# First projections with two groups in flight and the weight folding behind them; six score products and the shift stacked as 51 rows of one tile in the first attention

### Which function is being tuned?

```python
# block 1: attention, 16 heads of 8
q, k, v = split(layernorm(x) @ qkv_w.T)          # 128 columns each
q, k = l2norm(q), l2norm(k)                      # over all 128 columns
s = einsum('bhnd,bhkd->bhnk', q / sqrt(8), k / sqrt(8)) / temperature
x = x + (softmax(s) @ v) @ proj_w.T + proj_b
# block 2: six nodes, each an 8-head attention (heads of 16) over edge projections
q = ew[c, 0] * (nodes[in_q] @ We[eq] + be[eq])   # k and v alike
o = mha(q, k, v, Wq[c], Wk[c], Wv[c], Wo[c]); nodes[c] = act_w[c] * o + q
x = x + layernorm(nodes[5])
# block 3: a selective scan; block 4: block 2 again
```

### Which lines change?

`fold_weights` is gone as a phase: its matmuls and scalings stand at the end of `project_first`, its loads ahead of the groups' stores, and its plain scalings on GpSimd. `project_first` is unrolled, has two of most buffers and of the q/k banks, loads x in eight pieces, and takes v out of PSUM on ScalarE instead of VectorE; q and k are turned in 8 transposes of 128 columns instead of 16 of 64. It uses the class `RowNorm` of the later phases (the same instructions as `Norm`, two buffers each). In the first attention the parts are stacked without padding: 6 x 8 rows and 3 rows of shift, with one matmul a head in place of two; the rounds read 32 rows instead of 64. The node attentions keep their form.

```diff
+ONE_TILE = 6 * D1 + 3
-def fold_weights(nc, banks, wraw, scal, bias, wf_dram):
...
 # project_first: buffers and banks
-        turn_bank = (5, 6, 7, 0)
+        xn, xT = two("xn", [P, 4, C]), two("xT", [P, HALF])
+        qkn = two("qkn", [P, 4, 2, C])
+        vt = two("vt", [P, 2, 4, H, 2 * DH])
+        heads = two("heads", [P, 2, HALF])
...
+        qk_bank, v_bank, x_bank, turn_bank = ((1, 2), (7, 0)), 3, 4, (5, 6)
+        fold_bank, sum_bank = (4, 3, 1, 2, 7, 0), 4
 # sync
+                load_x(0)
+                sp.dma_start(wt[:, :], wqkv).then_inc(w_loaded, 16)
+                load_x(1)
+                sp.dma_start(trow[:, :], temp_rows).then_inc(loaded, 16)
+                sp.dma_start(pb[:, :], proj_b).then_inc(loaded, 16)
+                for j in range(2, NG):
+                    load_x(j)
+                sp.dma_start(sc[:, :, :], scal).then_inc(raw_loaded, 16)
+                sp.dma_start(be[:, :, :], bias).then_inc(raw_loaded, 16)
                 for c in range(NODES):
-                    sp.dma_start(raw[:, c, :], wraw[c]).then_inc(loaded, 16)
+                    sp.dma_start(raw[:, c, :], wraw[c]).then_inc(raw_loaded, 16)
+                for j in range(NG):
...
                 sp.wait_ge(cbias_out, 1)
+                sp.dma_start(wf_dram.rearrange("c p n -> p c n"), wf[:, :, :]).then_inc(wf_stored, 16)
 # tensor
                 def project(j):
                     pe.wait_ge(xT_copied, j + 1)
-                    wait(pe, qkn_ready, j)
-                    for t in range(4):
-                        for m in range(3):
-                            mm = nc.tensor.matmul(banks[:, 1 + m, t * C:(t + 1) * C], xT[:, t * P:(t + 1) * P],
+                    wait(pe, qkn_ready, j - 1)
+                    wait(pe, v_out, j)
+                    for m in range(3):
+                        out = v_bank if m == 2 else qk_bank[j % 2][m]
+                        for t in range(4):
+                            mm = nc.tensor.matmul(banks[:, out, t * C:(t + 1) * C], xT[j % 2][:, t * P:(t + 1) * P],
                                                   wt[:, m * C:(m + 1) * C], start=True, stop=True)
                     mm.then_inc(qkv_done, 1)
...
+                for j in range(NG):
+                    turn_x(j)
+                    if j > 1:
+                        turn_heads(j - 2)
+                    project(j)
+                turn_heads(NG - 2)
+                pe.wait_ge(raw_loaded, 16 * (NODES + 2))
+                pe.wait_ge(xT_copied, NG)
+                fold(0)
+                pe.wait_ge(v_out, NG)
+                fold(1)
+                fold(2)
+                fold(3)
+                turn_heads(NG - 1)
+                fold(4)
+                fold(5)
...
 # vector
+                for j in range(NG):
+                    normalise(j)
+                    if j + 1 < NG:
+                        variance(j + 1)
+                    if j > 0:
+                        scale_heads(j - 1)
+                scale_heads(NG - 1)
+                dve.wait_ge(raw_loaded, 16 * (NODES + 2))
+                for c in range(NODES):
+                    fold(c)
...
 # scalar
+                for j in range(NG):
+                    copy_turned(j)
+                    if j + 1 < NG:
+                        ln.root(nc, act, j + 1)
+                    if j > 0:
+                        norms(j - 1)
+                        take_v(j - 1)
+                    if j > 1:
+                        take_heads(j - 2)
...
 # gpsimd
+                for k in range(2):
+                    nc.gpsimd.memset(vt[k][:, :, :, :, 0:DH], 0.0).then_inc(const, 1)
+                    nc.gpsimd.memset(vt[k][:, :, :, :, DH:2 * DH], 1.0).then_inc(const, 1)
...
 # attention
+        head_rows = DH if ffn else D1
+        main_rows = 4 * head_rows
+        shift_row = SHIFT_ROW if ffn else 6 * D1
...
-            rows = slice(64 * b, 64 * b + KMAIN)
+            rows = slice(64 * b, 64 * b + main_rows)
...
+        def pe_score_at_once(p, out, g, kb, i, b):
+            rows, at = slice(64 * b, 64 * b + ONE_TILE), 4 * b + (g // 2) * 2 + i
+            return nc.tensor.matmul(out[:, b, :], ks[p][rows, at, kb * P:(kb + 1) * P],
+                                    qs[p][rows, at, (g % 2) * HALF:(g % 2 + 1) * HALF], start=True, stop=True)
...
-                    pe_score(p, out, g, kb, i, 0, True)
-                    pe_unit_round(pe, u, p, kind, step, i, 1)
-                    pe_score(p, out, g, kb, i, 0, False)
-                    pe_score(p, out, g, kb, i, 1, True)
-                    pe_unit_round(pe, u, p, kind, step, i, 0)
-                    pe_score(p, out, g, kb, i, 1, False).then_inc(s.b_filled, 1)
+                    if ffn:
+                        # the six lines above, unchanged
+                    else:
+                        pe_score_at_once(p, out, g, kb, i, 0)
+                        pe_unit_round(pe, u, p, kind, step, i, 1)
+                        pe_score_at_once(p, out, g, kb, i, 1).then_inc(s.b_filled, 1)
+                        pe_unit_round(pe, u, p, kind, step, i, 0)
...
         def stack_row(eng, p, parts, stack, part_of, j, b, stacked):
-            row, at, step = 64 * b + PART_ROW[j], 4 * (b if j < 4 else 1 - b), PART_STEP[j]
-            eng.dma_start(stack[p][row:row + step * (DH - 1) + 1:step, at:at + 4, :], parts[64 * b:64 * b + 64, part_of[j], :]
+            row, at, step = 64 * b + PART_ROW[j], 4 * b if j < 4 else rest_at(b), PART_STEP[j]
+            if j >= 4 and not ffn:
+                row += main_rows
+            eng.dma_start(stack[p][row:row + step * (head_rows - 1) + 1:step, at:at + 4, :],
+                          parts[64 * b:64 * b + 4 * head_rows, part_of[j], :]
                           ).then_inc(stacked, 16)
```

More of the change, by code:

```diff
@@ L97, in release, with project_first @@
             self.nc.all_engine_barrier()
-def fold_weights(nc, banks, wraw, scal, bias, wf_dram):
+def project_first(nc, banks, xres, ident, x_dram, wqkv, temp_rows, proj_b, qk_dram, v_dram, wraw, scal, bias, wf_dram):
     with ExitStack() as ctx:
-        ph = Phase(nc, ctx, "fold")
+        ph = Phase(nc, ctx, "proj")
+        two = lambda n, shape: [ph.sb(f"{n}{k}", shape) for k in range(2)]
+        wt = ph.sb("wt", [P, 3 * C])
+        trow, tinv, tscale = (ph.sb(n, [P, 1]) for n in ("trow", "tinv", "tscale"))
+        pb = ph.sb("pb", [P, C])
+        xn, xT = two("xn", [P, 4, C]), two("xT", [P, HALF])
+        square = ph.sb("square", [P, 8, C])
+        sumsq, norm, norm_g, rnorm = (two(n, [P, 8]) for n in ("sumsq", "norm", "norm_g", "rnorm"))
+        qkn = two("qkn", [P, 4, 2, C])
+        vt = two("vt", [P, 2, 4, H, 2 * DH])
+        heads = two("heads", [P, 2, HALF])
         raw = ph.sb("raw", [P, NODES, 8 * P])
@@ L108, in fold_weights, with x_rows @@
         wf = ph.sb("wf", [P, NODES, WF_N])
[L109 to L112, removed]
+        bv, bq = ph.sb("bv", [P, NODES]), ph.sb("bq", [P, NODES])
+        ln = RowNorm(ph, "ln", 1e-5)
+        x_loaded = [ph.sem(f"x_loaded{j}") for j in range(NG)]
+        stored, v_stored = ([ph.sem(f"{n}{k}") for k in range(2)] for n in ("stored", "v_stored"))
+        (w_loaded, loaded, const, tinv_ready, temp, x_normed, xT_done, xT_copied, qkv_done, v_out, sumsq_ready, norm_ready,
+         norm_guarded, rnorm_ready, qkn_ready, turned, heads_ready, biased, raw_loaded, prepared, folded, vbias, cbias,
+         cbias_out, wf_stored) = (ph.sem(n) for n in (
+             "w_loaded", "loaded", "const", "tinv_ready", "temp", "x_normed", "xT_done", "xT_copied", "qkv_done", "v_out",
+             "sumsq_ready", "norm_ready", "norm_guarded", "rnorm_ready", "qkn_ready", "turned", "heads_ready", "biased",
+             "raw_loaded", "prepared", "folded", "vbias", "cbias", "cbias_out", "wf_stored"))
+        qk_bank, v_bank, x_bank, turn_bank = ((1, 2), (7, 0)), 3, 4, (5, 6)
+        fold_bank, sum_bank = (4, 3, 1, 2, 7, 0), 4
+        def x_rows(j):
+            return xres[:, 4 * j:4 * j + 4, :]
         with nc.Block() as block:
@@ L115, in _, with load_x @@
             def _(sp):
-                for c in range(NODES):
-                    sp.dma_start(raw[:, c, :], wraw[c]).then_inc(loaded, 16)
-                sp.dma_start(sc[:, :, :], scal).then_inc(loaded, 16)
-                sp.dma_start(be[:, :, :], bias).then_inc(loaded, 16)
-                sp.wait_ge(cbias_out, 1)
-                sp.dma_start(wf_dram.rearrange("c p n -> p c n"), wf[:, :, :]).then_inc(stored, 16)
-                sp.wait_ge(stored, 16)
+                def load_x(j):
+                    sp.dma_start(x_rows(j), x_dram.rearrange("(t p) d -> p t d", p=P)[:, 4 * j:4 * j + 4, :]
+                                 ).then_inc(x_loaded[j], 16)
@@ new lines, in _ @@
+                for j in range(NG):
+                    at = j % 2
+                    sp.wait_ge(v_out, j + 1)
+                    for hg in range(2):
```

(188 more changed lines are left out.)

132 lines of the change are left out of this document (3 added, 129 removed).

### What does the profiler show before the change?

The page is one execution under the profiler, slowest core; times in us unless marked ns, Lnnn a source line. Parts: engine busy times, 40 slices in busy tenths (PEclk is TensorE's granted clock), DMA queues, the critical chain, the costliest instruction groups (busy, mean ns, idle before and its releaser), DMA issues. The chain is left out here.

```text
span 6103.6 us, 105513 instructions
## 1 busy us (share of the span) xinstructions
PE 5638.2 (92%) x40004; PEld 1742.0 (29%) x40004; DVE 5129.5 (84%) x8768; ACT 4329.1 (71%) x5084; POOL 1444.1 (24%) x1659
## 2 busy tenths in 40 slices
PE   5799987999999999999996775999999999999996
PEld 4122222222222222222222332222222222222221
DVE  4899966888888888888875996888888888888885
ACT  2477774777777777777774554677777777777774
POOL 0122201212212212212204985212212212212211
PEclk8799997999999999999997997899999999999998
DMA  3222203222222122122112333222222122122121
GB/s 125 80 77 77 66 23 98 66 83 93 64 84 93 63 86 93 61 88 93 62 45 67 123 121 104 69 84 93 63 86 93 62 87 93 62 87 90 63 77 51
DMA packets 275289, 487.07 MB, mean 80 GB/s; under 512 B 82004, under 2 KB 103636, under 8 KB 273764
## 3 DMA queue, kind: packets, MB, share of 16 engines
q1 hardware_dynamic: 272868, 477.24, 24.6%
q10 hardware_dynamic: 1920, 3.15, 0.2%
HBM read 219.29 MB, written 48.91 MB: 44 GB/s over the span
## 5 line engine op out<-in xcount | busy, mean ns | idle before, releaser
L896 DVE TENSOR_REDUCE ffn_half_max<-banks 128x1 f32<-128x512 f32 x6144 | 3795.6, 679 | 545.4 <-PE banks L605 517.4
L735 ACT ACTIVATE ffn_probs<-banks 128x1024 f32<-128x1024 f32 x3072 | 2977.1, 1021 | 696.7 <-PE banks L622 675.1
L622 PE MATMUL banks<-ffn_q_stack,ffn_k_stack 64*128 64x512 bf16 (+1 forms) x12288 | 2434.8, 379 | 31.1 <-ACT ffn_probs L735 4.1
L605 PE MATMUL banks<-ffn_k_stack,ffn_q_stack 64*128 64x512 bf16 x6144 | 2154.8, 386 | 32.7 <-DMA ffn_q_stack<-ffn_q_parts 26.7
L634 PE MATMUL banks<-ffn_probs,ffn_v 128*32 128x512 f32 x12288 | 1635.6, 605 | 0.0
L622 PEld LDWEIGHTS banks<-ffn_q_stack,ffn_k_stack 64*128 64x128 bf16 (+1 forms) x12288 | 728.1, 94 | 1537.6 <-ACT ffn_probs L735 1044.3
L605 PEld LDWEIGHTS banks<-ffn_k_stack,ffn_q_stack 64*128 64x128 bf16 x6144 | 571.0, 94 | 900.7 <-DVE ffn_half_max L896 686.8
L867 POOL CAST ffn_max_parts<-ffn_negmax 128x16 bf16<-128x16 f32 x192 | 37.9, 198 | 2827.2 <-DVE ffn_negmax L901 2827.2
L896 DVE TENSOR_REDUCE first_half_max<-banks 128x1 f32<-128x512 f32 x1024 | 631.9, 679 | 43.9 <-PE banks L605 41.7
L735 ACT ACTIVATE first_probs<-banks 128x1024 f32<-128x1024 f32 x512 | 497.7, 1021 | 130.3 <-PE banks L622 127.9
L622 PE MATMUL banks<-first_q_stack,first_k_stack 64*128 64x512 bf16 (+1 forms) x2048 | 402.8, 380 | 10.0 <-ACT first_probs L735 3.6
(11 more groups left out here) (224 smaller groups left out, 3733.2 us busy)
## 6 DMA issues: line engine op xcount, KB each, us to landing
ffn_k_stack<-ffn_k_parts SPq DMA_DIRECT2D x576, 128.0 KB, 2.6
ffn_q_stack<-ffn_q_parts SPq DMA_DIRECT2D x560, 128.0 KB, 2.4
scan_c_dma<-scan_bc SPq DMA_DIRECT2D x64, 512.0 KB, 3.8
ffn_xk<-node_values SPq DMA_DIRECT2D x48, 512.0 KB, 4.6
ffn_xq<-node_values SPq DMA_DIRECT2D x48, 512.0 KB, 5.6
ffn_xv<-node_values SPq DMA_DIRECT2D x48, 512.0 KB, 7.2
ffn_oT<-ffn_ctx_sb SPq DMA_DIRECT2D x768, 32.0 KB, 2.0
ffn_xr<-node_values SPq DMA_DIRECT2D x48, 512.0 KB, 4.3
```

The costliest lines, as they stand in the source:

```text
L605: nc.tensor.matmul(a_bank(key), qs[pa][rows, 4 * b + pair, qb * P:(qb + 1) * P], ks[pa][rows, 4 * b + pair, half * HALF:(half + 1) * HALF] ...
L622: return nc.tensor.matmul(out[:, b, :], ks[p][rows, at, kb * P:(kb + 1) * P], qs[p][rows, at, (g % 2) * HALF:(g % 2 + 1) * HALF], start=ma ...
L735: nc.scalar.activation(probs[:, at:at + 2, :], b_banks(key), ACT.Exp).then_inc(s.b_taken, 1)
L896: nc.vector.tensor_reduce(half_max[:, g % 2, r % 2, (r % 8) // 2, b, r // 8:r // 8 + 1], a_bank(key), AX.X, ALU.max, negate=True).then_inc ...
```

### How fast was the old version?

| what | value |
|---|---|
| median of 3 runs | 6106.34 us (6105.9 to 6107.55) |
| the profiled execution's own time | 6105.6 us |
| span of that execution | 6103.6 us |
| busy share of the span, PE / DVE / ACT / POOL | 92% / 84% / 71% / 24% |
| matrix work of the folding, in the timeline | from 13.92 to 33.50 us |
| `project_first`, first DMA to last DMA issued | 41.61 to 156.95 us |
| first attention, first DMA issued | 160.12 us |
| first and last row-maximum reduction of the first attention | 184.5 and 862.4 us |
| those reductions | 1024, 679 ns mean, 631.9 us busy, 43.9 us idle before them |
| exponentials of the first attention | 512, 1021 ns mean, 497.7 us busy |
| a step of the first attention, at 400 to 405 us | 2.50 us; its paired matmuls start every 0.22 us, its value products take 1.0 us |

### What was expected?

The prediction took waits to bound the kernel until 160 us and VectorE's reductions to 860 us. Minus 40 for the earlier attention, minus 15 and 5 within it, plus 8 for the clock gave minus 52: 6054 us, range 6030 to 6078.

### What happened to the run time?

The edit cost 5.5% of the run time.

| | before | after |
|---|---|---|
| median of 3 runs | 6106.34 us | 6463.39 us (6389.21 to 6471.53) |
| ratio after to before | | 1.0548, 95% interval 1.0429 to 1.0667 |
| profiled execution: its time / its span | 6105.6 / 6103.6 us | 6471.5 / 6469.7 us |
| first reduction of the first attention starts at | 184.5 us | 124.4 us |
| last one starts at | 862.4 us | 1228.3 us |

The spans divide cleanly. The first attention starts its reductions 60.1 us earlier; its 1024 reductions stretch over 1103.9 us instead of 677.9, plus 426.0; the rest of the program differs by 0.2 us. The sum, -60.1 + 426.0 + 0.2, is the 366.1 us between the spans.

A forecast was written before the change was run, and what follows sets the result against it.

The forecast's parts named there:

- a group would take 9.8 to 10.2 us: Projection before the first attention: two groups in flight, with v's copy behind the norms, instead of 10.85 us a group.
- minus 40: Start of the first attention: near 120 us instead of 160, from the faster projection and moved folding.
- the 15 us for what follows: After the last projection, ending at about 88 us: folding, the bias sums, the store and a barrier, 15 us.
- a step loses a third of its score and round slots: First attention, TensorE: fewer matmuls a step, expected to return half of VectorE's 30.4 us of waits, 15 us.
- The way to end slower: First attention: 32-row rounds and 51-row products don't run side by side, 2.76 us a step, 6133 us; slower 0.03.
- I took off 8 us: Clock in the first attention: a TensorE with gaps may be granted 0.95 and not 1.00, costing 8 us.
- 15 from fewer waits of VectorE: First attention: half of VectorE's 30.4 us of waits for TensorE back, as ScalarE's maximum copies stay in the ring.
- 5 from transfers and the tail: First attention: smaller stacking transfers and the last unit's tail, which VectorE doesn't pace, may give 5 us.

### Why was the prediction wrong?

The forecast was 6054 us, 52 us faster; the kernel took 6463.4 us, 357 us slower. The main cause is that the rounds (the matmuls whose scores VectorE reduces to the row maximum), cut from 64 to 32 rows, no longer run beside the score products, which have 51 rows. With the rounds at 33 rows and nothing else changed but a wait for the stacks, the kernel takes 6040.9 us; at 48 rows it takes 6034.0 us. The other way round, the new projection with the old attention took 6041.5 us, and with its rounds cut from 64 to 32 rows and nothing else changed it took 6529.4 us.

**The projection.** I predicted that a group would take 9.8 to 10.2 us, since the copy of v stands behind the norms and holds the next projection, and that the first attention would begin near 120 us, minus 40. The mechanism was right: the copy of v released seven of the eight groups. They started 9.14 us apart on average (8.42 to 9.99), the last one's matmuls ended at 80.8 us where I expected 88, and the attention began at 103.3 us, minus 57. The working also had a gap: 88 us and the 15 us for what follows make 103 and not 120. That 103 is what was measured is luck, as the tail took 22.5 us and the groups 7 us less than expected. The new projection with the old attention took 6041.5 us, 61 us less than before in the same comparison.

**The score products.** The step that failed was "a step loses a third of its score and round slots". It counted pairs, from six to four in a step, and took for granted that the remaining eight matmuls would still pair. They did not, although neighbours still lie on disjoint rows (0 to 50 beside 64 to 95). The time that a step needs on TensorE rose instead of falling: 8 x 0.32 + 1.0 = 3.56 us by the spacing, 3.54 measured, against 2.50 before, when VectorE was the limit. In the old trace products of 64 and of 35 rows and rounds of 64 rows all pair with one another, and in the runs 51 rows paired with 33 and with 48 but not with 32. What fits all of this is that a matmul takes a tile of 32 rows or a taller one by its row count, with 33 to 64 rows on one height, and that only tiles of one height run side by side; this is inferred from the pairs. The Trainium skill, in TensorEngine Tiling (Array Packing), section Tiling Modes, under Key Properties, says that changing the tiling mode, not just the tile, drains TensorE. By that rule every matmul of the new step waits for the one before it. The trace agrees: 0.32 us between unlike heights and 0.22 between like ones. The difference is about the 0.09 us of a weight load. In the new step the load starts at most 0.01 us ahead of its matmul (901.08 and 901.09 us), so it isn't hidden; that it makes up the whole difference was not tested.

**What the old trace could have told.** The value products are a third form (128 rows, 32 columns), and before the change they started 0.32 us behind the last score pair (403.24 behind 402.92 us), not 0.22. The price of a change of form stood in the profile. The new order puts it in front of each of eight matmuls.

**The way to end slower.** I did name that the 32-row rounds and 51-row products might not run side by side, and gave it 3%. It was priced at 0.22 us a matmul, a step of 2.76 us and 6133 us. The term was too small in two ways: the right spacing is 0.32 us, and the clock, below, was not in it. Between the first exponential and the last reduction there are 243 steps (256 less the 13 that the rounds run ahead). With the longer ones at the ends of units a step took (862.4 - 216.3) / 243 = 2.66 us before, and after, at full clock, (1228.3 - 619) / 168 = 3.63 us. The lost pairs are thus 243 x 0.97 = 235 us.

**The clock.** I took off 8 us because a TensorE with gaps might get less than the full clock. Where the pairs were kept there were gaps and no loss: with 48-row rounds TensorE was busy for 93.29 of the 100 us from 300 us on, at a granted clock of 1.00, which it had from 163 us on. The changed kernel showed no gaps (the ends of matmuls are modelled in the profile), and yet its granted clock, 0.50 when the steps began, stayed at 0.50 to about 619 us in the profiled run, but for 3.5 us. The first 75 steps took (619 - 156.4) / 75 = 6.17 us each instead of 3.63, which is 190 us. The two terms, 235 us for the lost pairs and 190 for the clock, are the 426 us by which the reductions stretched. The second is not fixed: the runs at 6471.5 and 6389.2 us had mean clocks of 0.929 and 0.943. Taken as time at half clock that is 919 and 728 us of the span, about 190 us apart, and 190 x 2.61 / 6.15 = 81 us (a step of 6.15 us at half clock takes 3.54 at full), against 82.3 measured. From the first reduction to the last, the changed kernel's clock rose only during the 16 matmuls on the whole array at the end of a unit, at 421 us for 3.5 us and at 619 us for good; why the first time did not last, and what held the clock down before, is not shown.

**The gain that was left.** I expected net 12 us in the attention: 15 from fewer waits of VectorE, 5 from transfers and the tail, less 8 for the clock. Even with the pairs it was about half of that: the reductions stretch over 671.9 us with 48-row rounds and 674.2 with 33-row rounds, against 675.8 with the old attention behind the new projection and 677.9 before. From 170 to 800 us VectorE waited for the rounds for 21.4 us with 48 rows and for 30.4 with the old attention, 9 us less and not 15. VectorE was the limit already, and its 1024 reductions alone are busy for 632 us. In all, the kernel with 48-row rounds took 69 us less than before in the same comparison, 61.5 of it by the new projection.

### What carries over to other kernels?

In these runs matmuls on disjoint rows ran side by side only where their row counts fall into the same tile height: 33, 48 and 51 rows paired as 35 and 64 had done, and 32 paired only with 32. Before shrinking a contraction to 32 rows, look at what its neighbours in program order use, and read the start-to-start spacing in the timeline at a place where forms change. If one kind must be small, take more rows than it needs rather than regroup the order: 33 and 48 rows kept the step at 2.50 us, while the new order with both products ahead of both rounds brought the pairs back but met the ring of banks, at 6103.9 us.

### What did the runs show of the hardware?

- Spacing of 512-column bf16 matmuls at full clock: 0.22 us between pairs of one height, 0.32 us wherever the form changes, whether a single matmul or a pair follows; 0.54 us between unlike heights at half clock.
- TensorE can stay at a granted clock of 0.50 for hundreds of microseconds although the profile shows it busy for all of them: to 619 us with the change, and to 444 us, the window from 300 to 400 us (the first line below) included, with the old products and 32-row rounds. Both kernels alternate forms without a break; the one with both products ahead of both rounds changes form four times a step and had a mean clock of 0.89 from 160 to 200 us and 1.00 from 200 to 800 us. With the old products and 32-row rounds the clock fell back as well, to a mean of 0.56 from 1200 to 1300 us:
```profile
300.00:400.00 100.00, 100.00 (x304) 17.25 (x304) 42.35 (x64) 32.03 (x33) 15.48 (x17) 0.50 0.02 6
...
1200.00:1300.00 100.00, 99.55 (x363) 20.67 (x363) 36.67 (x56) 38.80 (x41) 5.30 (x10) 0.56 0.03 7
```
- The busy share misleads here: TensorE shows 98.19 of 100 us before and 100.00 after, at 788 and 469 matmuls, with 20 and 16 to a step. The count of matmuls in a window of known clock, divided by those of a step, tells them apart.
